# Moving the later input loads of a residual convolution block from SyncE's DMA queue to ScalarE's

## The chip, the cores and the metric

The kernel runs on all 8 cores of one Trainium2 chip, each core with its own images and its own five engines and 16 DMA engines. The time is the device time in microseconds of the slowest core. Three runs of the kernel before gave 166.78, 167.32 and 167.75 us; the median is 167.32.

## The reference

The input `x` is 32 images of 56 x 56 pixels with 512 channels, float32. The block computes, with each `bn` an affine normalisation by given mean, variance, scale and shift:

```python
h = group_conv1x1(x, w1, b1)            # 8 groups, 512 -> 128 channels
h = jax.nn.relu(bn(h, bn1))
h = channel_shuffle(h, 8)
h = bn(depthwise3x3(h, dw_w, dw_b), bn2)
h = bn(h, bn3)
h = bn(group_conv1x1(h, w2, b2), bn4)   # 8 groups, 128 -> 512 channels
return jax.nn.relu(x + h)
```

So every input value is read once and every output value written once: 25.69 MB in and 25.69 MB out per core.

## The kernel before, in words

Each core takes 4 images and cuts them into 18 chunks of rows: chunks 0, 1, 16 and 17 have 7 rows (784 KB), the other 14 have 14 rows (1568 KB). A chunk is loaded whole, channels in 4 slices of 128 on the partitions, into one of 12 slots of the ring `x_sb`. The output of a chunk is written over its input in the same slot and stored from there, so a slot can take a new chunk only when its store has landed. The semaphores `loaded[slot]` and `stored[slot]` tell of both.

TensorE computes the first convolution (`conv1`, L468) of a chunk straight from `x_sb`; ScalarE applies scale, bias and relu into `r_sb` (`relu_r`, L322). The depthwise 3x3 convolution is nine multiply-adds per group of one or two chunks: the centre tap by ScalarE for the first seven groups (`centre`, L332) and by VectorE after that (L405), the eight others by VectorE (`tap`, L417), four early ones and four late ones; the late ones also need the first rows of the next chunk. For each chunk and each of the 4 slices, ScalarE writes the residual input plus the last bias into a pair of PSUM banks (`seed`, L342), TensorE adds the second convolution to it (`conv2`, L480), and ScalarE takes the relu of it back to `x_sb` (`relu_x`, L348).

The order of all this on TensorE and ScalarE is one list, `TURNS`: the turns of output chunk j, four "x" turns, have between them the "r" turns of the chunks that are 3 to 6 ahead (`LEADS`). For j = 0 the list asks for the relu of chunk 3, for j = 9 for that of chunk 15, each ahead of the output work of its chunk. Both engines follow the list in order.

All DMAs are issued by SyncE, in one order: the constants, loads 0 to 2, the matrix `outer` (320 KB), loads 3 to 11, then for each chunk c its store (`store`, L252 to L254; one DMA up to chunk 8, two for chunks 9 to 16, four for chunk 17), and after the store of chunk c, from c = 1 on, the load of chunk c + 11 (L266, L267). A store waits for `out_ready` of ScalarE (L253). A load of chunk 12 or later first waits for the store of the chunk that had its slot, 12 chunks before (L248). ScalarE issues no DMA; its first instruction is the square root of the variances (L309), which waits for the constants.

Of the kernel before, what the change touches and what calls it, by code (L numbers as in the profile page):

```python
# [29 lines left out]
KC = C // P  # L30
# [23 lines left out]
N_CHUNKS, N_GROUPS = len(CHUNKS), len(GROUP_CHUNKS)  # L54

X_RING = 12
S_RING = 4
R_RING = 2
PAIRS = 4
SEEDS_AHEAD = 2  # L60

LEADS = [3] * 6 + [4] * 2 + [5] * 2 + [6] * 8
R_BEFORE = [0, 1]
# [17 lines left out]
def pixels(c):  # L81

    return (CHUNKS[c][2] - CHUNKS[c][1]) * W


def first_pixel(c):
    return CHUNKS[c][0] * H * W + CHUNKS[c][1] * W
# [10 lines left out]
def group_rows(g):  # L98

    first, last = CHUNKS[chunks_of(g)[0]], CHUNKS[chunks_of(g)[-1]]  # L100
    return first[0], first[1], last[2]
# [6 lines left out]
def last_group_of(image):  # L108
    return max(g for g in range(N_GROUPS) if group_rows(g)[0] == image)
# [23 lines left out]
def centre_turn(g):  # L133


    t = TURNS.index(("r", chunks_of(g)[-1]))
    return t + (t > TURNS.index(("x", 0)))


def store_parts(c):  # L140

    if c == N_CHUNKS - 1:
        return [(k, k + 1) for k in range(KC)]
    return [(0, KC)] if c < N_CHUNKS // 2 else [(0, KC // 2), (KC // 2, KC)]


def build(nc, x, consts, outer, out):
    ctx = ExitStack()
    with ctx:
# [3 lines left out]
        def sem(name):  # L153
            return ctx.enter_context(nc.semaphore(name))
# [22 lines left out]
        loaded = [sem(f"loaded{k}") for k in range(X_RING)]  # L177
        stored = [sem(f"stored{k}") for k in range(X_RING)]
# [22 lines left out]
        def dram(buf, c, lo=0, hi=KC):  # L201

            whole = buf[first_pixel(c) * C:(first_pixel(c) + pixels(c)) * C].rearrange("(p f) -> p f", p=P)
            return whole[:, lo * pixels(c):hi * pixels(c)]

        def on_chip(c, lo=0, hi=KC):
            return x_sb[:, c % X_RING, lo * pixels(c):hi * pixels(c)]

        def by_bank(ap):
            return ap.rearrange("p (h n) -> p h n", n=HALF)  # L210
# [5 lines left out]
        def pair(t):  # L216
            kind, n = TURNS[t]
            first = 2 * (t % PAIRS)
            return ps[:, first:first + pixels(n // KC if kind == "x" else n) // HALF, 0:HALF]

        def wait_for_pair(eng, t):

            if t >= PAIRS:
                kind, n = TURNS[t - PAIRS]
                eng.wait_ge({"r": r_ready, "x": out_ready, "w2": w2_ready}[kind], n + 1)

        def r_rows(image, lo, hi):
            return r_sb[:, image % R_RING, lo * W:hi * W]

        def s_of_group(g):  # L230
            return s_sb[:, g % S_RING, 0:sum(map(pixels, chunks_of(g)))]
# [6 lines left out]
        def tap_column(dr, dc):  # L238
            k = TAP0 + 3 * (dr + 1) + dc + 1
            return par[:, k:k + 1]  # L240

        @block.sync
        def _(sp):
            def load(c):
                if c >= X_RING:

                    before = range(c % X_RING, c, X_RING)
                    sp.wait_ge(stored[c % X_RING], 16 * sum(len(store_parts(b)) for b in before))  # L248
                sp.dma_start(on_chip(c), dram(x, c)).then_inc(loaded[c % X_RING], 16)  # L249

            def store(c):
                for lo, hi in store_parts(c):  # L252
                    sp.wait_ge(out_ready, c * KC + hi)  # L253
                    sp.dma_start(dram(out, c, lo, hi), on_chip(c, lo, hi)).then_inc(stored[c % X_RING], 16)  # L254

            sp.dma_start(const_sb[:, :], consts).then_inc(consts_in, 16)  # L256
            load(0)
            load(1)
            load(2)
            sp.dma_start(outer_sb[:, :], outer).then_inc(outer_in, 16)  # L260
            for c in range(3, X_RING):
                load(c)
            for c in range(N_CHUNKS):
                store(c)

                if 1 <= c and c - 1 + X_RING < N_CHUNKS:  # L266
                    load(c - 1 + X_RING)  # L267
            for slot in range(X_RING):
                sp.wait_ge(stored[slot], 16 * sum(len(store_parts(c)) for c in range(slot, N_CHUNKS, X_RING)))

# [34 lines left out]

        @block.scalar
        def _(act):
            act.wait_ge(sqrt_in, 1)
            nc.scalar.activation(sq_out[:, :], sq_in[:, :], ACT.Sqrt).then_inc(sqrt_done, 1)  # L309

            def copy_w2(t):
                act.wait_ge(w2_scaled, 1)
                nc.scalar.copy(w2_sb[:, :], ps[:, 2 * (t % PAIRS)]).then_inc(w2_ready, 1)  # L313

            def relu_r(t, c):
                image, lo, hi = CHUNKS[c]
                if c == 0:
                    act.wait_ge(bn1_ready, 1)
                if image >= R_RING:
                    act.wait_ge(tapped_late, N_LATE * (last_group_of(image - R_RING) + 1))  # L320
                act.wait_ge(c1_done, c + 1)  # L321
                nc.scalar.activation(by_bank(r_rows(image, lo, hi)), pair(t), ACT.Relu, bias=bias1,  # L322
                                     scale=scale1).then_inc(r_ready, 1)

            def centre(g):
                if g == 0:
                    act.wait_ge(taps_ready, 1)
                    act.wait_ge(beta_ready, 1)
                if g >= S_RING:
                    act.wait_ge(c2_done, KC * GROUP_CHUNKS[g - S_RING][1])  # L330
                act.wait_ge(r_ready, GROUP_CHUNKS[g][1])
                nc.scalar.activation(s_of_group(g), r_rows(*group_rows(g)), ACT.Identity, bias=beta,  # L332
                                     scale=tap_column(0, 0)).then_inc(centred_act, 1)

            def seed(t, u):
                c, k = u // KC, u % KC
                if u == 0:
                    act.wait_ge(bias4_ready, 1)
                    act.wait_ge(banks_open, 2 * PAIRS)
                wait_for_pair(act, t)  # L340
                act.wait_ge(loaded[c % X_RING], 16 * (c // X_RING + 1))  # L341
                nc.scalar.activation(pair(t), by_bank(on_chip(c, k, k + 1)), ACT.Identity,  # L342
                                     bias=bias4[:, k:k + 1]).then_inc(seeded, 1)

            def relu_x(t, u):
                c, k = u // KC, u % KC
                act.wait_ge(c2_done, u + 1)
                nc.scalar.activation(by_bank(on_chip(c, k, k + 1)), pair(t), ACT.Relu).then_inc(out_ready, 1)  # L348

            for t, (kind, n) in enumerate(TURNS):  # L350
                ahead = TURNS[t + SEEDS_AHEAD] if t + SEEDS_AHEAD < len(TURNS) else ("", 0)
                if ahead[0] == "x":
                    seed(t + SEEDS_AHEAD, ahead[1])
                if kind == "r":
                    relu_r(t, n)
                elif kind == "x":
                    relu_x(t, n)
                else:
                    copy_w2(t)
                for g in CENTRES_BY_ACT:  # L360
                    if t == centre_turn(g):
                        centre(g)
# [189 lines left out]
```

## Time and profile before

| | value |
|---|---|
| median of three runs | 167.32 us |
| span of the profiled execution, slowest core (7) | 165.2 us |
| time of the profiled execution outside its span | not recorded; the median lies 2.1 us above the span |
| spans of the 8 cores | 158.2 to 165.2 us |
| busy TensorE, VectorE, ScalarE | 79%, 77%, 77% of the span |
| busy DMA engines, queue q1 | 95.1% |
| moved | 26.11 MB read, 25.69 MB written, 314 GB/s over the span |

The profile is of one execution, on its slowest core. The span goes from the first to the last instruction of that core. Busy shares are averages over stages with different limits. The landing of a DMA is when its semaphore has come in.

### The profile page before, as it was taken

The page shows a single profiled execution, that of the slowest core. Times are in us where ns is not written, and L with a number is a line of the kernel's source. Part 1 is how long each engine was busy: PE and PEld are TensorE (multiplying, and loading weights), DVE is VectorE, ACT ScalarE, POOL GpSimd, SP SyncE. Part 2 cuts the span into 40 slices and gives each one's busy share as a digit, 9 for nine tenths or more (in the row PEclk, how much of TensorE's full clock was granted, in tenths as well). Part 3 has the DMA queues.
Part 4 walks back from the last instruction along what each step waited for, and adds up shares of the span by engine and source line. Part 5 has one row for each costly group of instructions (what it writes and reads, how often), then busy time and mean ns, then how long its engine had stood idle before and what let it go on. Part 6 is the DMA issues. An engine that isn't in the chain of part 4 may idle for free.

```text
span 165.2 us, 1624 instructions; the slowest of 8 cores (158.2 to 165.2 us)
## 1 busy us (share of the span) xinstructions
PE 129.7 (79%) x528; PEld 54.8 (33%) x528; DVE 126.4 (77%) x136; ACT 127.2 (77%) x172; POOL 5.7 (3%) x19
## 2 busy tenths in 40 slices
PE   6171967799898895959189399599999999998910
PEld 2010422235343352525035135254344444443300
DVE  2419689999999999999999999999797199900000
ACT  3033469989999998869637739699999999999920
POOL 2200800000000000000000000000000000000000
PEclk9999999999999999999978969999999999999985
DMA  4999999999999997999999999999999999999990
GB/s 59 264 321 347 319 319 355 334 337 346 328 336 337 330 400 185 252 246 310 310 286 343 362 273 359 296 366 286 425 358 332 340 346 351 355 351 357 355 359 29
DMA packets 7063, 51.89 MB, mean 314 GB/s; under 512 B 784, under 2 KB 1424, under 8 KB 4368
## 3 DMA queue, kind: packets, MB, share of 16 engines
q1 hardware_dynamic: 7056, 51.80, 95.1%
q8 instruction: 4, 0.07, 0.2%
q14 instruction: 3, 0.02, 0.1%
HBM read 26.11 MB, written 25.69 MB: 314 GB/s over the span
## 4 chain that ended last, share of the span: by engine, by line
DMA 53%; ACT 25%; issue 8%; PE 7%; SPq 2%; ACTq 0%
DMA out<-x_sb 33%; DMA x_sb<-x 20%; ACT ps L342 17%; ACT x_sb L348 6%; PE ps L480 4%; PE ps L468 3%; ACT r_sb L322 1%; SPq L249 1%; SPq L260 1%; ACT s_sb L332 0%; SPq L256 0%; ACTq L341 0%; ACTq L321 0%
## 5 line engine op out<-in xcount | busy, mean ns | idle before, releaser
L417 DVE SCALAR_TENSOR_TENSOR s_sb<-r_sb,const_sb,s_sb 128x770 f32<-128x770 f32 (+11 forms) x112 | 118.9, 1122 | 9.2 <-ACT s_sb L332 6.2
L480 PE MATMUL ps<-s_sb,w_sb 128*128 128x392 f32 x256 | 96.7, 517 | 6.3 <-ACT ps L342 4.0
L480 PEld LDWEIGHTS ps<-s_sb,w_sb 128*128 128x128 f32 x256 | 45.5, 193 | 58.9 <-ACT ps L342 19.9
L342 ACT ACTIVATE ps<-x_sb,work_sb 128x784 f32<-128x784 f32 (+1 forms) x72 | 64.7, 898 | 0.0
L348 ACT ACTIVATE x_sb<-ps 128x784 f32<-128x784 f32 (+1 forms) x72 | 56.8, 801 | 3.0 <-PE ps L480 3.0
L468 PE MATMUL ps<-x_sb,const_sb 128*32 128x392 f32 x256 | 29.1, 573 | 20.2 <-DMA x_sb<-x 20.2
L322 ACT ACTIVATE r_sb<-ps,work_sb 128x784 f32<-128x784 f32 (+1 forms) x18 | 17.1, 949 | 25.8 <-PE ps L468 25.8
L468 PEld LDWEIGHTS ps<-x_sb,const_sb 128*32 128x32 f32 x256 | 6.9, 117 | 38.7 <-DMA x_sb<-x 25.5
L405 DVE TENSOR_SCALAR s_sb<-r_sb,const_sb,work_sb 128x784 f32<-128x784 f32 (+2 forms) x7 | 5.2, 744 | 5.6 <-PE ps L480 5.6
L332 ACT ACTIVATE s_sb<-r_sb,work_sb,const_sb 128x784 f32<-128x784 f32 (+2 forms) x7 | 8.0, 1140 | 0.2
L487 PE MATMUL ps<-zeros 1*128 1x512 bf16 x8 | 3.6, 626 | 1.3 <-POOL zeros L284 1.3
L301 POOL TENSOR_SCALAR diagonal<-outer_sb,work_sb 128x128 f32<-128x128 f32 x4 | 3.0, 763 | 9.4 <-DMA outer_sb<-outer 9.4
L378 DVE TENSOR_SCALAR sq_in<-const_sb 128x7 f32<-128x7 f32 x1 | 0.2, 170 | 2.9 <-DMA const_sb<-consts 2.9
L487 PEld LDWEIGHTS ps<-zeros 1*128 1x128 bf16 x8 | 1.0, 136 | 3.0 <-issue 1.7
L458 PEld LDWEIGHTS ps<-diagonal,outer_sb 128*128 128x128 f32 x8 | 1.4, 246 | 1.5 <-issue 1.3
L309 ACT ACT_TABLE_LOAD x1 | 1.3, 1283 | 0.7 <-PEq L538 0.7
L458 PE MATMUL ps<-diagonal,outer_sb 128*128 128x128 f32 x8 | 1.8, 354 | 0.1
L309 ACT ACTIVATE sq_out<-sq_in 128x7 f32<-128x7 f32 x1 | 0.2, 208 | 1.1 <-DVE sq_in L378 1.1
L313 ACT COPY w_sb<-ps 128x512 f32<-128x512 f32 x1 | 0.6, 573 | 0.0
L284 POOL MEMSET zeros<- 1x512 bf16 x1 | 0.5, 514 | 0.3 <-POOLq L538 0.3
L388 DVE TENSOR_SCALAR newton<-newton 128x7 f32<-128x7 f32 x2 | 0.3, 170 | 0.1
L304 POOL TENSOR_TENSOR work_sb<-work_sb,const_sb 128x4 f32<-128x4 f32 x1 | 0.4, 385 | 0.1
(24 smaller groups left out, 4.6 us busy)
## 6 DMA issues: line engine op xcount, KB each, us to landing
x_sb<-x SPq DMA_DIRECT2D x14, 1568.0 KB, 24.3
out<-x_sb SPq DMA_DIRECT2D x16, 784.0 KB, 14.3
out<-x_sb SPq DMA_DIRECT2D x7, 1568.0 KB, 16.8
x_sb<-x SPq DMA_DIRECT2D x4, 784.0 KB, 8.4
out<-x_sb SPq DMA_DIRECT2D x2, 392.0 KB, 6.2
out<-x_sb SPq DMA_DIRECT2D x4, 196.0 KB, 3.9
outer_sb<-outer SPq DMA_DIRECT2D x1, 320.0 KB, 14.3
const_sb<-consts SPq DMA_DIRECT2D x1, 85.5 KB, 2.1
```

What stands on the lines that cost most here:

```text
L249: sp.dma_start(on_chip(c), dram(x, c)).then_inc(loaded[c % X_RING], 16)
L301: nc.gpsimd.tensor_scalar(diagonal[:, k], ident, scale4[:, k:k + 1], None, ALU.mult)\
L322: nc.scalar.activation(by_bank(r_rows(image, lo, hi)), pair(t), ACT.Relu, bias=bias1, scale=scale1).then_inc(r_ready, 1)
L332: nc.scalar.activation(s_of_group(g), r_rows(*group_rows(g)), ACT.Identity, bias=beta, scale=tap_column(0, 0)).then_inc(centred_act, 1)
L342: nc.scalar.activation(pair(t), by_bank(on_chip(c, k, k + 1)), ACT.Identity, bias=bias4[:, k:k + 1]).then_inc(seeded, 1)
L348: nc.scalar.activation(by_bank(on_chip(c, k, k + 1)), pair(t), ACT.Relu).then_inc(out_ready, 1)
L405: nc.vector.tensor_scalar(s_of_group(g), r_rows(*group_rows(g)), tap_column(0, 0), beta, ALU.mult, ALU.add).then_inc(centred_dve, 1)
L417: nc.vector.scalar_tensor_tensor(dst, rows(r_rows(image, lo + dr, hi + dr), dc), tap_column(dr, dc), dst, ALU.mult, ALU.add).then_inc(done, 1)
L458: last = nc.tensor.matmul(ps[:, 2 * (t % PAIRS), k * P:(k + 1) * P], outer_sb[:, P + k * P:P + (k + 1) * P], diagonal[:, k], start=(k == 0 ...
L468: last = nc.tensor.matmul(bank(t, h)[2 * MID * k:2 * MID * (k + 1)], w1_sb[:, k], x_sb[:, c % X_RING, at:at + HALF], start=True, stop=True)
L480: last = nc.tensor.matmul(bank(t, h), w2_sb[:, k * P:(k + 1) * P], s_of(c, h * HALF, (h + 1) * HALF), start=False, stop=True, skip_group_c ...
L487: nc.tensor.matmul(ps[:, b], zeros[0:1, 0:P], zeros[:, :], start=True, stop=True).then_inc(banks_open, 1)
```

## The change

SyncE issues the constants, loads 0 to 5 with `outer` in between, and then only stores. ScalarE issues loads 6, 7 and 8 after its square root, and load c + 9 after the last relu (`relu_x`) of chunk c. For loads 12 to 17 the wait for the store of the slot's earlier chunk moves with the load to ScalarE. Slots, semaphores, sizes and the order of everything else stay.

```diff
+LOADS_BY_SP = 6
...
         def _(sp):
             def load(c):
-                if c >= X_RING:
-
-                    before = range(c % X_RING, c, X_RING)
-                    sp.wait_ge(stored[c % X_RING], 16 * sum(len(store_parts(b)) for b in before))
                 sp.dma_start(on_chip(c), dram(x, c)).then_inc(loaded[c % X_RING], 16)
...
-            for c in range(3, X_RING):
+            for c in range(3, LOADS_BY_SP):
                 load(c)
             for c in range(N_CHUNKS):
                 store(c)
-
-                if 1 <= c and c - 1 + X_RING < N_CHUNKS:
-                    load(c - 1 + X_RING)
...
         def _(act):
+            def load(c):
+                if c >= X_RING:
+                    before = range(c % X_RING, c, X_RING)
+                    act.wait_ge(stored[c % X_RING], 16 * sum(len(store_parts(b)) for b in before))
+                act.dma_start(on_chip(c), dram(x, c)).then_inc(loaded[c % X_RING], 16)
+
             act.wait_ge(sqrt_in, 1)
             nc.scalar.activation(sq_out[:, :], sq_in[:, :], ACT.Sqrt).then_inc(sqrt_done, 1)
...
+            for c in range(LOADS_BY_SP, LOADS_BY_SP + 3):
+                load(c)
             for t, (kind, n) in enumerate(TURNS):
...
                 elif kind == "x":
                     relu_x(t, n)
+                    c = n // KC + LOADS_BY_SP + 3
+                    if n % KC == KC - 1 and c < N_CHUNKS:
+                        load(c)
```

## Rows read from the trace of the kernel before

**Rows 1.** The page: busy time per engine, the data queue, the chain by engine.
```profile
PE 129.7 (79%) x528; PEld 54.8 (33%) x528; DVE 126.4 (77%) x136; ACT 127.2 (77%) x172; POOL 5.7 (3%) x19
...
q1 hardware_dynamic: 7056, 51.80, 95.1%
...
DMA 53%; ACT 25%; issue 8%; PE 7%; SPq 2%; ACTq 0%
```

**Rows 2.** Spans and granted clocks of the cores.
```profile
core 4: 164.1 us, clock 0.959
...
core 6: 159.8 us, clock 0.970
```

**Rows 3.** Stretches, core 7, last row core 6; last columns PEclk, DMA share, GB/s.
```profile
1.00:30.00 29.00, 17.90 (x90) 5.83 (x91) 18.82 (x41) 13.45 (x22) 5.24 (x15) 1.00 0.94 294
30.00:60.00 30.00, 27.36 (x148) 11.42 (x147) 29.64 (x26) 29.52 (x38) 0.00 (x0) 1.00 0.99 341
62.50:65.00 2.50, 0.59 (x9) 0.10 (x1) 2.50 (x3) 2.50 (x4) 0.00 (x0) 1.00 0.58 133
65.00:115.00 50.00, 39.56 (x159) 18.95 (x160) 49.44 (x36) 36.07 (x46) 0.00 (x0) 0.93 1.00 306
115.00:120.00 5.00, 5.00 (x20) 2.04 (x20) 3.79 (x5) 5.00 (x8) 0.00 (x0) 1.00 1.02 418
120.00:160.00 40.00, 36.77 (x95) 15.47 (x93) 19.66 (x29) 37.89 (x56) 0.00 (x0) 0.99 1.01 352
...
65.00:115.00 50.00, 43.26 (x176) 20.81 (x176) 49.44 (x36) 40.18 (x52) 0.00 (x0) 0.93 1.00 334
```

**Rows 4.** SyncE's timeline: start us, length us, line, operation, count.
```profile
3.86 10.31 SPq L249 DMA_DIRECT2D x_sb<-x  x9
28.90 6.48 SPq L254 DMA_DIRECT2D out<-x_sb  x2
62.27 0.34 SPq L249 DMA_DIRECT2D x_sb<-x  x1
```

**Rows 5.** TensorE's timeline: conv1 on chunks 3, 15, 16; conv2 on chunk 5.
```profile
22.13 1.52 PE L468 MATMUL ps<-x_sb,const_sb 128*32 128x392 f32 x16 [1.52 <-DMA x_sb<-x]
...
64.90 5.53 PE L480 MATMUL ps<-s_sb,w_sb 128*128 128x392 f32 x16 [1.91 <-DVE s_sb L417]
...
105.02 1.52 PE L468 MATMUL ps<-x_sb,const_sb 128*32 128x392 f32 x16 [1.74 <-DMA x_sb<-x]
...
111.95 0.87 PE L468 MATMUL ps<-x_sb,const_sb 128*32 128x392 f32 x8
```

**Rows 6.** ScalarE's timeline: square root; relu of chunk 3; ends of chunks 2, 4, 17.
```profile
3.10 0.21 ACT L309 ACTIVATE sq_out<-sq_in 128x7 f32<-128x7 f32 x1 [1.09 <-DVE sq_in L378]
...
23.73 1.00 ACT L322 ACTIVATE r_sb<-ps,work_sb 128x784 f32<-128x784 f32 x1 [1.27 <-PE ps L468]
...
44.34 0.83 ACT L348 ACTIVATE x_sb<-ps 128x784 f32<-128x784 f32 x1
...
61.84 0.91 ACT L348 ACTIVATE x_sb<-ps 128x784 f32<-128x784 f32 x1
...
157.60 0.50 ACT L348 ACTIVATE x_sb<-ps 128x392 f32<-128x392 f32 x1 [0.21 <-PE ps L480]
```

**Rows 7.** VectorE's timeline: taps from 21.08 (window 20 to 28) and from 84.45.
```profile
21.08 7.41 DVE L417 SCALAR_TENSOR_TENSOR s_sb<-r_sb,const_sb,s_sb 128x770 f32<-128x770 f32 x9 [0.43 <-ACT s_sb L332]
...
84.45 14.14 DVE L417 SCALAR_TENSOR_TENSOR s_sb<-r_sb,const_sb,s_sb 128x1540 f32<-128x1540 f32 x8
```

**Rows 8.** DMA issues by form: count, KB each, median us to landing.
```profile
out<-x_sb SPq DMA_DIRECT2D x7, 1568.0 KB, 16.8
...
const_sb<-consts SPq DMA_DIRECT2D x1, 85.5 KB, 2.1
```

**Rows 9.** DMA queues in the window 37 to 38 us: packets, MB, share.
```profile
q8 instruction: 1, 0.02, 5.7%
```

**Rows 10.** Stores of core 4 by line: the first and the last issue.
```profile
L254 SPq DMA_DIRECT2D out<-x_sb x29: 332/333/978, 29.8 to 159.7; - x29
```

## The prediction

> **What bounds the kernel now.** First the page's totals: PE, DVE and ACT are each busy 77 to 79% of the span, while the one DMA queue q1 fills 95.1% of the 16 DMA engines' time, and DMA makes 53% of the chain of waits [rows 1]. The cores come next: the two of a pair differ at the same clock, core 6 has 159.8 us beside core 7's 165.2, and core 4 164.1 [rows 2]. Then stretches of the slowest core, 7 [rows 3]: loads alone run at 341 GB/s (30 to 60), loads and stores mixed at 306 (65 to 115; 334 on core 6), stores alone at 352. A part of the low mixed rate is queueing: at 62.5 to 65 the DMA engines are 58% busy and move 133 GB/s, because SyncE had nothing else in the queue.
>
> SyncE's timeline shows why [rows 4]: its twelve loads are issued by 14.2 us, two stores at 28.9 and 35, then nothing until 62.27. It stands in front of load 12 until store 0 has landed, and store 0 stands behind 17.7 MB of loads. So loads 12 to 17 come late and TensorE waits for them [rows 5]: chunk 15's first matmul is at 105.02. From there ScalarE runs almost without a hole to 157.6 + 0.5 = 158.1 [rows 6]. VectorE is a third, hidden bound: its taps follow each other without a pause, the ones chunk 9 needs end at 95 us (below). Three things lie close together near 100 us: the landing of chunk 15, VectorE's taps, and all that ScalarE still has to do.
>
> **The change, part by part.** I follow one moment, the start of chunk 9's output work: after the 1.52 us of chunk 15's matmuls [rows 5], 106.5 now. From it to ScalarE's end are 158.1 − 106.5 = 51.6 us, of which the change touches nothing.
>
> *The first loads.* Chunks 6, 7, 8 (1568 KB each by the tile's size, together 4.82 MB) are issued by ScalarE after its square root, at 3.31 us [rows 6]; SyncE issues its fourth load only at 3.86 [rows 4]. Up to and with chunk 3, SyncE's list holds 85.5 + 784 + 784 + 1568 + 320 + 1568 KB = 5.23 MB. How two lists share the engines no row of before shows for data. The bounds: chunk 3 has none of the three ahead of it (its matmul stays at 22.13 [rows 5]) or all of them. Then it needs 10.05 MB: 8.5 by 30 us (29 × 0.294), the rest at 0.341 until 34.5 [rows 3], and 2.1 us to land, as the smallest load took [rows 8]: 36.6, a delay of 14.5 us. The nearest row: at 37 to 38 us one packet of q8, an instruction fetch, is served while q1 still holds some 20 us of loads [rows 9], so a second queue does not wait until the first is empty. If the two get equal halves, ScalarE's 4.8 MB are through before SyncE's 5.2 MB. I take the whole, 14.5 us.
> By the Trainium skill (DMA: Bandwidth & Descriptors, Queues, rings and completion order) each DMA engine goes round robin over its queues, packet by packet. By that rule the delay is the 14.5 us; by the row alone service in order of issue stays open, one or two chunks ahead, 4.7 to 9.4 us.
>
> *What the delay does to the engines.* ScalarE works without a hole from chunk 3's relu (23.73) to the end of chunk 4 (61.84 + 0.91 = 62.75) [rows 6]. This end moves by 14.5, plus five load issues in its stream at 0.34 us [rows 4], 1.7: to 79.0. VectorE had slack: it starts chunk 2's taps at 21.08 and does seven of the nine in 7.41 us, to 26.9, before the first tap that reads chunk 3, whose relu ended at 24.7 [rows 6, 7]. So it moves by 14.5 − 2.1 = 12.4. The taps for chunk 5 (TensorE waited for them until 64.90 [rows 5]) end at 77.3, hidden behind ScalarE's 79.0. Those for chunk 9 end with the sixth of the eight ops from 84.45 on, 84.45 + 6/8 × 14.14 = 95.1 [rows 7]; then 107.5. Of the three first issues on ScalarE each may take what nine took SyncE at that time, 10.31/9 = 1.15 us [rows 4]: behind them is the relu of chunk 0, which has to wait for its load anyway, and VectorE has pauses until 21 us, so I cost them nothing; without that cover it were 3.4 us.
>
> *The later loads.* ScalarE issues load c + 9 when chunk c is done. Chunks 0, 1, 2, 4 end now at 28.9, 35.0, 45.2, 62.75 [rows 4, 6], chunk 3 half-way between, and with the shift at 43.4, 49.9, 60.4, 69.5, 79.0. Chunks 5 and 6 follow at 6.93 us (chunk 15's first matmul to chunk 16's, one output chunk with one relu [rows 5]) and an issue: 86.3, 93.6. Each moment puts a load in one queue and a store, without a delay now, in the other: twice 2.41 MB, then 3.21. Nine first loads and constants, 13.3 MB, are served at 44.1, the next 4.8 MB at 58.7; then nothing until 60.4, 1.7 us lost. For the rate with two kinds in two queues the rows give 306 (mixed) and 418 (115 to 120, where the last load and stores overlap) [rows 3]. I take 330, next to core 6's 334, as the stretch with 133 weighs on core 7. Then a chunk's pair takes 9.73 us. Load 15 is issued at 93.6 behind the rest of load 14 and shares with stores 6 and 7; it is through after five pairs, at 109.1; matmul 111.2, chunk 9 starts at 112.7. ScalarE would be there at 79.0 + 4 × 6.93 + 1.4 = 108.1, VectorE at 107.5, so the load counts: 6.2 us later than 106.5. The reason lies in the even share: before, only stores 0 to 4 were ahead of load 15; now 0 to 6 are served beside it, 3.2 MB more, 9.7 us, of which the earlier flow gives 3.5 back.
>
> *The end.* ScalarE ends at 112.7 + 51.6 = 164.3. At 109.1, 17.8 of 51.9 MB are left, at 352 GB/s until 159.7, so the last stores meet an empty queue. Core 4 is such a case: last store issued at 159.7, span 164.1, 4.4 us [rows 2, 10] (7.1 on core 7). Span 168.7. The median of the runs shown, 167.32, lies 2.1 above the profiled span of 165.2; what lies around the span and the spread of runs are mixed in this; I add it: **170.8 us**, +2.1%. SyncE's removed waits are worth nothing by themselves, they were DMA time. ScalarE's new waits for stores: a whole store took 16.8 us to land [rows 8], so store 3 (69.5) is in at 86.3, before ScalarE asks at 93.6; no stop.
>
> **The rivals.**
> *A, faster.* SyncE's first loads are hardly delayed (order of issue, one chunk ahead, 1.61/0.341 = 4.7 us) and two queues overlap loads and stores well. Place: chunks 0 to 3, then the mixed stretch; it decides from a rate of some 338 on. VectorE moves by 2.6, chunk 9's taps to 97.7. 18.1 MB are through at 58.1; with 376, half-way from 334 to 418, five pairs end at 100.8, chunk 9 starts at 104.4, span 160.4, time 162.5; with 418 it is 158.2. For it: the 418. Against: before such slices come low ones (133), and two neighbours together had only 640 GB/s.
> The skill (same page, Issuing engines are not separate DMA queues) says that DMAs of several engines share the same 16 DMA engines and save only issue time; by it the rate stays at core 6's and A gives 167.9.
> *B, no difference.* The full delay, but 365 GB/s or more. Then ScalarE itself sets chunk 9, 108.1: ScalarE's end 159.7, span 164.1, time 166.2; it nears 168 at 350.
> *C, slower still.* Only 306 GB/s: five pairs in 52.5 us, chunk 9 at 116.5, time 174.6. Or ScalarE stops before a load since stores take over 24 us to land; relus, seeds and through them TensorE stand behind it, some 3 us: 174.
> *D, the change does not make a second queue.* Everything is served in order of issue; load 15 then stands ahead of store 6: the sum of A at 330, 168.4, less 4.9: 163.5 to 168.4.
>
> **How the numbers follow.** My case with 315 to 350 GB/s, 168.0 to 173.1: 0.47. C 0.15, B 0.14, A 0.16, D 0.08. A measurement can't tell less than 0.5% from no change, that is 166.5 to 168.2. Slower: 0.47 + 0.15, less the edge, 0.61; faster: most of A, a third of B, half of D, 0.23; same: 0.16. The range reaches over A's middle and C and leaves out one in ten at each side: 162 to 175; my case's own is 168.0 to 173.1.
>
> **What would show it.** Right: the first matmul on chunk 3 near 36.6; VectorE's unbroken taps from 33 us on; chunk 15's matmul near 111; two data queues in the DMA table; idle DMA near 60 us; the cores of a pair closer together. Wrong: chunk 3's matmul before 30 (A, D), over 350 GB/s between 65 and 110 (A, B), ScalarE idle before a load with a store as releaser (C).

## The result and the profile after

The changed kernel takes 174.17 us (median of four runs, 172.78 to 174.64) beside 167.05 us for the kernel before in the same rounds: a ratio of 1.041, 95% interval 1.034 to 1.048. It is slower, by twice what was forecast, inside the forecast range (162 to 175). In some executions of these kernels the cores of one die run slower or the whole is over 1.5% longer; the times in us are medians of all executions, the ratios leave such executions out. The profiled execution took 172.78 us; its slowest core, 1, has a span of 171.0.

The page of the changed kernel: DMA share and GB/s in 40 slices of 4.3 us, the data queues, and the chain by engine.

```profile
DMA  5999999999499999999999999999999656746676
GB/s 69 288 301 355 315 349 354 323 338 340 117 229 405 313 296 355 244 356 338 335 364 311 296 349 300 338 324 314 427 358 338 276 242 253 301 201 288 276 318 245
...
q1 hardware_dynamic: 5328, 34.14, 55.0%
q10 hardware_dynamic: 1728, 17.66, 34.2%
...
DMA 31%; ACT 28%; PE 15%; DVE 11%; issue 11%; SPq 2%; ACTq 0%; DVEq 0%
```

Where one queue filled 95.1% of the engines' time [rows 1], two now fill 55.0 and 34.2, 89% together. The engines idle in two places: a notch at 43 us and the last 38 us, from 132 on. Their chain share fell from 53 to 31%: at the end the kernel waits for ScalarE, with little left to store.

TensorE's timeline of core 1: the first convolution on chunks 2, 3, 15, 16 and 17 (start us, length us, line, instruction; in brackets the idle time before and what ended it). The lines answer to [rows 5]; those are of core 7, the slowest before.

```profile
23.23 2.84 PE L473 MATMUL ps<-x_sb,const_sb 128*32 128x392 f32 x16 [7.81 <-DMA x_sb<-x]
36.11 2.84 PE L473 MATMUL ps<-x_sb,const_sb 128*32 128x392 f32 x16 [1.72 <-DMA x_sb<-x]
...
113.63 2.62 PE L473 MATMUL ps<-x_sb,const_sb 128*32 128x392 f32 x16 [2.31 <-DMA x_sb<-x]
122.20 0.87 PE L473 MATMUL ps<-x_sb,const_sb 128*32 128x392 f32 x8
128.69 0.87 PE L473 MATMUL ps<-x_sb,const_sb 128*32 128x392 f32 x8
```

Chunk 3 starts 14.0 us later than the 22.13 of before, chunk 15 8.6 us later than 105.02 (as means over the eight cores 14.5 and 10.9 us), and it still waits for its load. The issue of load 15 comes 20.9 us before that matmul, where before it came 14.9 us before it [rows 5]. SyncE's issue of load 15 in the kernel before, core 7, then, from ScalarE's timeline of the changed kernel, core 1, the same issue and ScalarE's last instruction:

```profile
90.13 0.34 SPq L249 DMA_DIRECT2D x_sb<-x  x1
...
92.68 0.33 ACTq L306 DMA_DIRECT2D x_sb<-x  x1
...
167.84 0.50 ACT L348 ACTIVATE x_sb<-ps 128x392 f32<-128x392 f32 x1 [0.21 <-PE ps L485]
```

ScalarE ends at 168.3, 10.2 us after the 158.1 of before [rows 6]. The stretches of core 1 (last columns: granted clock, DMA share, GB/s) answer to [rows 3]:

```profile
1.00:30.00 29.00, 9.50 (x40) 2.02 (x40) 11.64 (x33) 6.05 (x8) 2.38 (x10) 1.00 0.95 299
30.00:60.00 30.00, 23.94 (x121) 9.85 (x122) 22.07 (x23) 21.74 (x33) 4.38 (x6) 1.00 0.91 297
42.50:47.50 5.00, 4.84 (x25) 1.69 (x24) 5.00 (x6) 4.68 (x9) 0.00 (x0) 1.00 0.49 138
60.00:110.00 50.00, 43.96 (x205) 20.39 (x206) 49.69 (x32) 44.69 (x55) 0.00 (x0) 0.97 1.01 323
110.00:120.00 10.00, 7.69 (x31) 3.37 (x30) 9.86 (x9) 6.64 (x9) 0.00 (x0) 0.83 1.00 326
120.00:160.00 40.00, 39.78 (x119) 17.61 (x117) 33.48 (x43) 39.74 (x53) 0.00 (x0) 1.00 0.74 292
```

The mixed stretch is not slower than before (the kernel before, same stretch of its core 7):

```profile
60.00:110.00 50.00, 37.65 (x160) 17.64 (x159) 49.44 (x34) 36.07 (x46) 0.00 (x0) 0.93 0.97 300
```

Over the eight cores the means are 311 GB/s before and 322 now. So bytes move a little faster from 60 to 110 us and yet load 15 lands later: more bytes go ahead of it. From 1 us to 2.1 us before the matmul, the stretches add up to 8.53 + 10.23 + 42.9 × 0.300 = 31.6 MB before and 8.67 + 8.91 + 16.15 + 0.5 = 34.2 MB after. Loads 0 to 15 and the constants are 24.5 of these; so 7.1 MB of stores went ahead before and 9.7 after, 1.6 chunks more. How the queues shared is in the DMA view of core 1 (q10 is ScalarE's queue, q1 SyncE's; columns packets, MB, share of the engines' time). From 5 to 30 us both held loads:

```profile
q10 hardware_dynamic: 384, 4.42, 51.9%
q1 hardware_dynamic: 577, 3.87, 48.6%
```

The two byte counts are close by accident: ScalarE's first packets came only between 8 and 9 us, and many of SyncE's packets were small. From 20 to 25 us, before the 320 KB of `outer` in SyncE's queue had landed (29.2 us):

```profile
q10 hardware_dynamic: 122, 1.35, 74.9%
q1 hardware_dynamic: 123, 0.41, 25.5%
```

As many packets were served from each queue, and three times the bytes from the one with the larger packets. From 70 to 100 us q10 held loads and q1 stores:

```profile
q10 hardware_dynamic: 421, 4.82, 54.2%
q1 hardware_dynamic: 444, 4.97, 45.4%
```

Here the packets of both queues are of one size, so the bytes are even within 3% as well; the engines' time was 54 to 45.

### The profile page after: what moved, and what is told of

Read it like the earlier page. It is cut to its first block, busy times and chain, and to the rows that moved or that the text cites. A ratio compares the mean times of both kernels' runs of the same rounds, so it can differ in the third digit from the quotient of the medians.

```text
span 171.0 us, 1624 instructions; the slowest of 8 cores (168.6 to 171.0 us)
## 1 busy us (share of the span) xinstructions
PE 132.1 (77%) x528; PEld 55.7 (33%) x528; DVE 126.7 (74%) x136; ACT 127.3 (74%) x172; POOL 7.2 (4%) x19
## 3 DMA queue, kind: packets, MB, share of 16 engines
q10 hardware_dynamic: 1728, 17.66, 34.2%
## 4 chain that ended last, share of the span: by engine, by line
DMA 31%; ACT 28%; PE 15%; DVE 11%; issue 11%; SPq 2%; ACTq 0%; DVEq 0%
DMA x_sb<-x 31%; ACT ps L342 18%; DVE s_sb L422 11%; PE ps L485 10%; ACT x_sb L348 6%; PE ps L473 5%; ACT r_sb L322 2%; ACT s_sb L332 1%; SPq L246 1%; SPq L257 1%; SPq L253 0%; ACTq L341 0%; ACTq L306 0%; DVEq L429 0%
## 5 line engine op out<-in xcount | busy, mean ns | idle before, releaser
L485 PEld LDWEIGHTS ps<-s_sb,w_sb 128*128 128x128 f32 x256 | 45.5, 193 | 61.2 <-ACT ps L342 21.1
L473 PE MATMUL ps<-x_sb,const_sb 128*32 128x392 f32 x256 | 30.3, 593 | 21.3 <-DMA x_sb<-x 21.3
L463 PE MATMUL ps<-diagonal,outer_sb 128*128 128x128 f32 x8 | 2.8, 496 | 5.5 <-POOL diagonal L295 5.5
L295 POOL TENSOR_SCALAR diagonal<-outer_sb,work_sb 128x128 f32<-128x128 f32 x4 | 4.2, 1073 | 21.3 <-DMA outer_sb<-outer 21.3
L463 PEld LDWEIGHTS ps<-diagonal,outer_sb 128*128 128x128 f32 x8 | 2.0, 311 | 7.4 <-issue 6.6
L297 POOL TENSOR_TENSOR work_sb<-work_sb 128x4 f32<-128x4 f32 x1 | 0.7, 666 | 0.0
## 6 DMA issues: line engine op xcount, KB each, us to landing
x_sb<-x ACTq DMA_DIRECT2D x10, 1568.0 KB, 16.4
x_sb<-x SPq DMA_DIRECT2D x4, 1568.0 KB, 34.1
```

The costliest lines, as they stand in the source:

```text
L295: nc.gpsimd.tensor_scalar(diagonal[:, k], ident, scale4[:, k:k + 1], None, ALU.mult)\
L463: last = nc.tensor.matmul(ps[:, 2 * (t % PAIRS), k * P:(k + 1) * P], outer_sb[:, P + k * P:P + (k + 1) * P], diagonal[:, k], start=(k == 0 ...
L473: last = nc.tensor.matmul(bank(t, h)[2 * MID * k:2 * MID * (k + 1)], w1_sb[:, k], x_sb[:, c % X_RING, at:at + HALF], start=True, stop=True)
L485: last = nc.tensor.matmul(bank(t, h), w2_sb[:, k * P:(k + 1) * P], s_of(c, h * HALF, (h + 1) * HALF), start=False, stop=True, skip_group_c ...
```

## The experiments

Three theories stood at first. **S**: the delay of chunk 3 at the start costs the time. **D**: the later loads do, since they are issued nine chunks ahead instead of eleven and share with stores. **Q**: the second queue itself does, by its rate. In all tables "chunk 15" is the start of its first matmul, mean over the eight cores of the profiled execution (lowest to highest), "ratio" is that to the kernel before in the same rounds, with its 95% interval. The kernel before has 102.1 (98.3 to 105.5), the changed one 113.0 (111.0 to 114.9).

### One part alone: the first three loads

```diff
-            for c in range(3, X_RING):
+            for c in [3, 4, 5, 9, 10, 11]:
                 load(c)          # SyncE, the rest as before
+            for c in range(6, 9):    # ScalarE, at its first
+                act.dma_start(on_chip(c), dram(x, c)).then_inc(loaded[c % X_RING], 16)
```

> The kernel before, with one edit: loads 6, 7, 8 are issued by ScalarE at its first, SyncE keeps the rest in its old order (0 to 5, 9 to 11, then stores and loads 12 to 17). Theory S (start-up): the three loads in the second queue push chunk 3 back, its first matmul comes at 36 us instead of 22.1 and the whole compute chain moves by 12 to 14 us. The DMA engines stay full, because nine more megabytes of loads lie in SyncE's queue. So VectorE reaches chunk 9 at 107.5 instead of 95 and ScalarE's last stretch starts at 107 to 110 (before: 106.5, the changed kernel: 116): 168 to 171 us. Theory D (the later loads alone, through the even share and the hole at 43 us, make it slow; the start-up delay is covered by slack): 167 us, within 0.5% of before.

Measured 167.52 us, ratio 0.995 (0.991 to 0.998); chunk 15 at 108.5 (106.6 to 109.7). TensorE's timeline of core 1, chunks 3 and 15:

```profile
37.40 2.84 PE L470 MATMUL ps<-x_sb,const_sb 128*32 128x392 f32 x16 [4.43 <-DMA x_sb<-x]
...
109.66 1.52 PE L470 MATMUL ps<-x_sb,const_sb 128*32 128x392 f32 x16
```

The delay at the start is there in full, and chunk 15 no longer waits for its load (no bracket): the compute chain is later than the DMA, as S said. But the time is not 168 to 171. After chunk 15's start come ScalarE's 53.6 us (53.1 before), and then only 2.6 instead of 7.1 us until the end (163.3 to 165.9): its last stores meet an empty queue. S falls as the explanation of the 4%: the start-up delay alone costs nothing.

### The other part alone: the later loads

```diff
-LOADS_BY_SP = 6
+LOADS_BY_SP = 9
...
-            for c in range(LOADS_BY_SP, LOADS_BY_SP + 3):
-                load(c)
...
-                    c = n // KC + LOADS_BY_SP + 3
+                    c = n // KC + LOADS_BY_SP
```

> The changed kernel, with loads 6, 7, 8 back at SyncE (loads 0 to 8 in a row), ScalarE issues only load c + 9 after chunk c. Theory S: chunk 3's first matmul is back at 22 us, load 9 is issued at 29 us while the first loads still run, so there is no hole in the DMA at 43 us; most of the loss is gone: 166 to 169 us. Theory D: the stores now share evenly with loads 9 to 17 from 29 us on, chunk 15 lands at 109 or later, 170 us or more as in the changed kernel (174).

Measured 173.78 us, ratio 1.027 (1.018 to 1.037); chunk 3 at 21.9, chunk 15 at 111.4 (108.9 to 113.8). On core 2:

```profile
21.72 1.52 PE L471 MATMUL ps<-x_sb,const_sb 128*32 128x392 f32 x16 [0.56 <-DMA x_sb<-x]
...
113.48 2.84 PE L471 MATMUL ps<-x_sb,const_sb 128*32 128x392 f32 x16 [4.18 <-DMA x_sb<-x]
```

The head start of 14 us is gone by chunk 15. The part with the later loads carries most of the loss. That the two parts together (1.041) cost more than this one is likely, but the intervals overlap.

### Depth without a second queue

SyncE issues all, nine and then ten chunks deep (before: twelve at the start, then load c + 11 behind store c):

```diff
-            for c in range(3, X_RING):
+            for c in range(3, 9):          # ten deep: range(3, 10)
                 load(c)
             for c in range(N_CHUNKS):
                 store(c)
-
-                if 1 <= c and c - 1 + X_RING < N_CHUNKS:
-                    load(c - 1 + X_RING)
+                if c + 9 < N_CHUNKS:       # ten deep: c + 10
+                    load(c + 9)
```

> No second queue: SyncE issues loads 0 to 8, then for each chunk its store and then load c + 9. It has the changed kernel's depth of nine chunks, without ScalarE's queue and without the start-up delay. If the second queue as such (its even share between loads and stores) costs time, this is faster than the kernel with only the later loads on ScalarE by 2 us or more; if only depth and order of issue matter, the two agree within 1 us. By the sums of the prediction (330 GB/s, store 6 ahead of load 15) I expect 165 to 168 us. Chunk 15's first matmul near 105.

> One queue as before, ten chunks deep: SyncE issues loads 0 to 9, then each store and behind it load c + 10. Between the kernel before (load 15 behind stores 0 to 4) and the nine-deep one-queue kernel (behind stores 0 to 6, 177.4 us, first matmul on chunk 15 at 111 to 119): here it is behind stores 0 to 5. Theory H, in one queue the bytes ahead of load 15 decide: one store, 4.9 us, on each side, so chunk 15's first matmul at 107 to 113 and 171 to 174 us. If only the number of loads at the start matters, or the gap at 62 us, the time is not in the middle: under 170 or over 175 us.

| one queue, depth | stores ahead of load 15 | chunk 15 | us | ratio |
|---|---|---|---|---|
| before, 11 | 0 to 4 | 102.1 (98.3 to 105.5) | 167.31 | 1 |
| 10 | 0 to 5 | 109.8 (107.7 to 113.1) | 171.24 | 170.55 / 167.31 = 1.019, from two executions (170.81, 170.29), no interval |
| 9 | 0 to 6 | 115.1 (111.2 to 119.1) | 177.39 | 1.048 (1.036 to 1.060) |

The nine-deep expectation of 165 to 168 us was plainly wrong; it left out what two more stores ahead of load 15 cost. The two steps down in depth cost 7.7 and 5.3 us at chunk 15, and about 2 and 3% of the time, with a single queue and no start-up delay. Q falls: with the same depth of nine the two queues (1.027) are better than the one (1.048), although from 60 to 110 us the one queue moved 326 GB/s and the two 318 (means over the cores). In one queue depth is order, and order decides. From this came theory **L** for the next runs: what delays load 15 is the number of stores issued before it, also with two queues.

(The nine-deep kernel ran beside a median of 168.19 us for the kernel before; the table shows the 167.31 of the ten-deep one's rounds.)

### Depth with the second queue

```diff
-            for c in range(LOADS_BY_SP, LOADS_BY_SP + 3):
+            for c in range(LOADS_BY_SP, LOADS_BY_SP + 4):   # eight deep: + 2
                 load(c)
...
-                    c = n // KC + LOADS_BY_SP + 3
+                    c = n // KC + LOADS_BY_SP + 4           # eight deep: + 2
```

> The changed kernel, ten chunks deep instead of nine: ScalarE issues loads 6 to 9 at its first and load c + 10 after chunk c. Theory L (what delays load 15 is the number of stores that the engines serve before it: here stores 0 to 5 instead of 0 to 6, one chunk of 1.61 MB, 4.9 us, less): chunk 15's first matmul at about 109 instead of 112 to 114, time 168 to 171 us. Theory Q (the second queue itself, by slower mixing or by its start-up delay, costs the time, depth does not matter): 173 to 175 us as the changed kernel; chunk 3 comes still later, at 41 us.

> The changed kernel, eight chunks deep: ScalarE issues loads 6 and 7 at its first and load c + 8 after chunk c. Theory L: store 7 too is served before load 15, chunk 15's first matmul at 117 to 119, 178 to 180 us. Theory Q: the start-up delay is shorter (chunk 3 at 32 us), so 170 to 174 us, no slower than the changed kernel.

Ten deep: 174.5 us, ratio 1.035 (1.030 to 1.041), chunk 15 at 114.7 (112.9 to 116.2). Eight deep: 182.53 us, ratio 1.083 (1.076 to 1.090), chunk 15 at 119.7 (116.8 to 121.8). Eight went as theory L said. Ten did not by its matmul on chunk 15, but it did by its load: load 15 landed at 106.6 us (mean over the cores, 104.2 to 108.7) against 113.1 (111.2 to 115.1) in the changed kernel, 6.5 us earlier, and on none of the eight cores does the matmul on chunk 15 wait for it. Core 7: the issue of load 15 and its way to landing (16.4 us, so 107.1), then what stood behind ScalarE's wait in front of load 17.

```profile
90.66 0.34 ACTq L306 DMA_DIRECT2D x_sb<-x  x1
x_sb<-x ACTq DMA_DIRECT2D x1, 1568.0 KB, 16.4
...
109.44 0.92 ACT L342 ACTIVATE ps<-x_sb,work_sb 128x784 f32<-128x784 f32 x1 [2.87 <-DMA out<-x_sb]
...
110.42 5.91 PE L485 MATMUL ps<-s_sb,w_sb 128*128 128x392 f32 x12 [2.24 <-ACT ps L342]
116.25 1.52 PE L473 MATMUL ps<-x_sb,const_sb 128*32 128x392 f32 x16
```

What sets chunk 15 here is the compute chain. Its start is later still (chunk 3 at 38.7 us, mean), and ScalarE now stops in front of loads whose slots are not yet stored, 1.9 to 4.8 us in all on each core, 3.4 on core 7. The stretches of the same core:

```profile
1.00:30.00 29.00, 10.13 (x43) 2.60 (x43) 12.24 (x33) 6.05 (x8) 3.07 (x12) 0.99 0.97 303
30.00:60.00 30.00, 21.61 (x101) 8.85 (x101) 19.86 (x22) 18.56 (x30) 2.66 (x4) 0.79 0.99 328
60.00:105.00 45.00, 41.29 (x196) 18.16 (x194) 43.19 (x28) 41.34 (x51) 0.00 (x0) 0.96 1.00 315
```

To 2.1 us before the landing this is 8.8 + 9.8 + 14.2 = 32.8 MB, 8.3 of stores, where the changed kernel had 9.7: the tenth chunk is served before the sharing begins. The notch at 43 us is gone too (0.99 of the engines busy from 30 to 60). So this run doesn't tell how two queues share. A second theory, **H**, does not count what was issued before load 15 but what is out beside it: while both queues have work each gets half, however deep the loads are queued, so every store that is out delays the loads. The swapped kernels can tell H from L.

### Queues the other way round

All 18 loads by SyncE in order, twelve deep; ScalarE issues the stores, first right behind the relu that completes them, then one turn later.

```diff
             # SyncE
+            for c in range(3, N_CHUNKS):
+                load(c)
             # ScalarE, after relu_x(t, n); the second kernel does it for u = n - 1
+                    for lo, end in store_parts(c):
+                        if end == hi:
+                            act.wait_ge(out_ready, c * KC + hi)
+                            act.dma_start(dram(out, c, lo, hi), on_chip(c, lo, hi)).then_inc(stored[c % X_RING], 16)
```

> Queues the other way round: SyncE issues all 18 loads in order (12 to 17 after the store of their slot), ScalarE issues each store right after the relu that completes it. Twelve chunks deep, no start-up delay (chunk 3's first matmul at 22), stores start at 29 instead of 62 us. Theory S expects no hole in the DMA and a time of 163 to 167 us, at or below before. Theory D (two queues that share evenly make the loads late): stores 0 to 6 are served beside loads 9 to 15, chunk 15 no earlier than 109, 169 us or more.

> The swapped kernel (all loads on SyncE, stores on ScalarE), but ScalarE issues each store one output turn later, so that it does not stand until its own relu is done. Theory L: chunk 15's first matmul stays at 110 to 115, as stores 0 to 6 still go before load 15; what the swapped kernel (185 us) had above the changed one (174) came from ScalarE's stops in front of its stores, and goes: 173 to 177 us. If it stays above 182 us, the 11 us had another cause.

Right behind: 185.28 us, ratio 1.099 (1.091 to 1.106), chunk 15 at 112.9. One turn later: 172.29 us, ratio 1.023 (1.019 to 1.027), chunk 15 at 111.1 (108.8 to 113.8). Twelve deep and without a start-up delay, chunk 15 is where it is in the changed kernel, and on every core of both it waits for its load. This is where L falls and H holds. In the second kernel, core 1, load 15 was issued by 79.7 us, after stores 0 to 3 only (4.8 MB), and still took 31.4 us to land, behind the loads before it in its own queue and beside the stores. Up to 2.1 us before that 33.9 MB had moved, 9.4 of stores, as in the changed kernel: stores 4 to 6, issued from 81.19 on, were served beside it. The load's line, and the two queues from 85 to 109 us, q1 now with loads and q10 with stores:

```profile
x_sb<-x SPq DMA_DIRECT2D x1, 1568.0 KB, 31.4
...
q1 hardware_dynamic: 377, 3.83, 56.9%
q10 hardware_dynamic: 363, 4.15, 42.8%
```

The 13 us between the two kernels are ScalarE's stops for its own results. In the first of them, core 1, the seed behind the store waits for the relu before it (total us, times, longest us):

```profile
ACT ps L332 <- ACT x_sb L338: 9.9, 21, 0.5
```

With the stores one turn later this core has no such wait.

### Stores held back

In the swapped kernel, stores 0 to 5 are issued two chunks later and store 6 one; in the changed kernel, stores 0 to 6 one chunk later:

```diff
+HELD = {0: 2, 1: 2, 2: 2, 3: 2, 4: 2, 5: 2, 6: 1}      # swapped kernel, chunks of delay per store
```

```diff
-                    sp.wait_ge(out_ready, c * KC + hi)      # changed kernel
+                    sp.wait_ge(out_ready, c * KC + hi + (KC if c < 7 else 0))
```

> The swapped kernel with stores one turn later, and in addition stores 0 to 5 are held back until two more chunks are done and store 6 until one more is; the loads (SyncE, twelve deep) are as they were. Theory H (two queues with work share evenly, so every store that is out takes half the engines from the loads, however deep these are queued; what counts is which bytes are served before load 15 and whether VectorE and ScalarE keep up): fewer stores beside the loads until 85 us, chunk 15's first matmul at 100 to 106 instead of 109 to 114, time 163 to 168 us. Theory Q (mixing loads and stores from two queues lowers the rate, the order does not matter): 171 to 174 us, as without holding.

> The changed kernel; the only edit is that SyncE issues store c, for c up to 6, only when chunk c + 1 is done too. Depth, queues and start-up delay are those of the changed kernel. Theory H: one store less beside load 15, 1.6 MB less at half share at the end, chunk 15's first matmul 2.4 to 4.9 us earlier, at 108 to 111 (VectorE and ScalarE could do 107), time 169 to 172 us, unless ScalarE stops in front of loads 12 to 15, whose slots come free a chunk later. Theory Q: 173 to 175 us.

Swapped and held: load 15 landed at 102.0 (mean, 100.5 to 103.2) instead of 111.2 us, and chunk 15, no longer waiting for it on any core, came at 105.3 (102.4 to 107.9) instead of 111.1, as H said; but 171.97 us, ratio 1.015 (1.006 to 1.025), not 163 to 168, and its interval meets that of the swapped kernel without holding. Chunk 17 took the place of chunk 15, on core 7:

```profile
106.65 1.52 PE L469 MATMUL ps<-x_sb,const_sb 128*32 128x392 f32 x16
113.74 0.87 PE L469 MATMUL ps<-x_sb,const_sb 128*32 128x392 f32 x8
126.71 1.54 PE L469 MATMUL ps<-x_sb,const_sb 128*32 128x392 f32 x8 [6.12 <-DMA x_sb<-x]
```

Its load needs the slot of chunk 5, whose store had been held; TensorE stood 6.1 us before it, and VectorE 12.1 us behind TensorE:

```profile
141.22 0.48 DVE L406 TENSOR_SCALAR s_sb<-r_sb,const_sb,work_sb 128x392 f32<-128x392 f32 x1 [12.11 <-PE ps L481]
```

Held in the changed kernel: 173.76 us, ratio 1.030 (1.026 to 1.035), chunk 15 at 112.9 (109.1 to 115.8), no earlier than without, and load 15 landed at 112.1 instead of 113.1, where H wanted 2.4 to 4.9 us. Here the exception of the expectation came in: ScalarE stopped in front of loads, 2.4 to 6.2 us in all on each core, on core 4 for 4.8 us.

```profile
ACT ps L342 <- DMA out<-x_sb: 4.8, 1, 4.8
```

Load 15 was issued 1.4 us later and took 2.4 us less: holding stores costs in slots what it gives in share. The first kernel of the pair supports H; the second decides nothing.

### A version that beats both

Only one or two of the first loads go to ScalarE, everything else as before:

```diff
-            for c in range(3, X_RING):
+            for c in [3, 4, 5, 8, 9, 10, 11]:      # one load: 7 too
                 load(c)
+            for c in range(6, 8):                  # ScalarE, at its first; one load: range(6, 7)
+                act.dma_start(on_chip(c), dram(x, c)).then_inc(loaded[c % X_RING], 16)
```

> The kernel before with only load 6 issued by ScalarE at its first; SyncE keeps all others in the old order. With three such loads the kernel took 0.9947 of before. Theory L: bytes ahead of load 15 are those of before, and VectorE's chain moves by 4.8 - 2 = 3 us only, so chunk 15's first matmul is at 100 to 105 and the end is as in the three-load kernel or a little earlier: 165 to 168 us. A rival, that the three loads helped because the late compute let the last stores meet an empty queue: no gain over before, 167 to 169 us.

> The kernel before with loads 6 and 7 issued by ScalarE at its first, all others by SyncE in the old order; between the kernels with three such loads (0.9947 of before) and one (0.9975). Chunk 3's first matmul at 31 to 33 us, chunk 15's at 103 to 107, 166 to 168 us: 0.990 to 1.000 of before. Theory H sees no reason for more, since the bytes ahead of load 15 are the same in all of them; if the start-up delay cost time by itself, it would lie above the kernel with one such load.

| first loads on ScalarE | chunk 3 | chunk 15 | us | ratio |
|---|---|---|---|---|
| 1 (load 6) | 26.7 | 103.7 (100.2 to 105.7) | 167.62 | 0.998 (0.994 to 1.001) |
| 2 (6, 7) | 31.2 | 104.5 (102.8 to 106.2) | 166.10 | 0.993 (0.990 to 0.997) |
| 3 (6, 7, 8) | 36.5 | 108.5 (106.6 to 109.7) | 167.52 | 0.995 (0.991 to 0.998) |

With two, the kernel is 0.7% faster than before (0.3 to 1.0%) and beats both; three can't be told from two, and with one the gain can't be told from none. Chunk 3 moves by 4.5 to 5.4 us per load, one chunk at 341 GB/s is 4.7. Ten microseconds of delay at chunk 3 move chunk 15 by only 2.4. Core 1 of the kernel with two, stretches:

```profile
60.00:110.00 50.00, 45.70 (x210) 21.09 (x209) 49.65 (x31) 46.10 (x58) 0.00 (x0) 0.97 0.95 299
110.00:120.00 10.00, 10.00 (x41) 4.45 (x40) 9.86 (x9) 10.00 (x14) 0.00 (x0) 1.00 0.96 364
120.00:160.00 40.00, 37.35 (x96) 15.75 (x95) 29.19 (x40) 38.48 (x57) 0.00 (x0) 1.00 0.99 361
```

Here the mixed stretch has the rate of core 7 before, and the last 40 us have 361 GB/s beside its 352 [rows 3]; but over the cores this stretch has 313 to 361 now and 308 to 354 before, so it does not show where the gain comes from. Its cores lie within 159.5 to 164.2 us, those of before within 158.2 to 165.2. Why the delay makes the cores more alike was not tried.

## Why the prediction was right, and where not

The direction, the place and the order of magnitude were right; the size, +2.1% against a measured +4.1%, was half. By its own steps:

- *Chunk 3 behind the three loads, 14.5 us.* Forecast 36.6, measured 36.11 on core 1 and 35.8 as the mean. That a second queue is served at once was taken from one packet of another queue [rows 9]; it is now seen directly, but it is even in packets and not in bytes: 122 and 123 packets, 1.35 and 0.41 MB from 20 to 25 us. The rule of the Trainium skill (DMA: Bandwidth & Descriptors, Queues, rings and completion order), round robin by packet, agrees with these counts. Rivals A and D fall with chunk 3's start.
- *VectorE 12.4 us and ScalarE 16.2 us later.* ScalarE was to reach the end of chunk 4 at 79.0 and was there at 76.5 (load 13, which comes behind it, was issued at 76.70), 13.7 us later than before: the five load issues, counted at 1.7 us, cost it nothing visible. VectorE's centre op that was at 98.51 before is at 113.79 on core 1, 15.3 later instead of 12.4: chunk 3's matmuls took 2.84 us and not 1.52, and VectorE stood another 1.8 us before a centre op of ScalarE at 58.3. Both stayed ahead of load 15, so neither error reached the time. One sign of being right missed: the taps were to run unbroken from 33 us on; seven ran from 28.32, then VectorE stood 6.01 us for chunk 3's relu, and they ran on from 40.13.
- *The hole, 1.7 us near 60.* It came at 42.5, since the first nine loads were through before the first store: on core 1 138 GB/s over 5 us, a loss of 3 us at 341 (on cores 0, 3, 4 and 7 the same window has 247 to 275). The step took the end of the loads at 44.1 and load 9 at 43.4 as seamless. Load 9 was issued at 43.49, nothing moved from 44.0 to 45.5, and from 46 to 50 us core 1 had 198 GB/s. It is a mis-sized term. The ten-deep run, without the hole, had load 15 earlier and was no faster.
- *330 GB/s in the mixed stretch.* Measured 323 to 326: with 49 us of it, 1 us of the difference.
- *Chunk 9 at 112.7.* Measured 113.63 + 2.62 = 116.25: 2.4 from the load itself, and 1.1 because chunk 15's matmuls took 2.62 us and not 1.52; the granted clock of 110 to 120 us was 0.83, after a wait of 2.31 us for the load.
- *ScalarE's last stretch, 51.6 us.* 168.3 − 116.25 = 52.1. Right.
- *The tail, 4.4 us.* 2.7. The last stores did meet an empty queue, more so than on core 4 of before, and the cores of a pair did come closer together: at most 2.1 us apart, before 5.2 to 5.7.
- *Around the span, 2.1 us.* 1.8 in the profiled execution (172.78 − 171.0). The other three runs took 173.96 to 174.64 with 1.8 or 1.9 around their longest spans, so its own time was the lowest of the four, and part of the 3.4 us from 170.8 to 174.17 is that; 2.0 of them stand within the profiled execution, where the load (2.4), the slower matmuls (1.1) and ScalarE's stretch (0.5) are set off by the tail (−1.7) and what lies around the span (−0.3).
- *The price of the even share*: two more stores ahead of load 15, 3.2 MB, less 3.5 us. This was the core of the argument. By the byte sums 2.6 MB more went ahead, 34.2 MB in all, as in the forecast (34.1). What did not come is the 3.5 us that the earlier flow was to give back: up to the landing the mean rate is 310 GB/s both before and now, where the forecast had 315. That load 15 waits for stores served ahead of it the runs with one queue show by itself, at 5.3 to 7.7 us a store, more than the 4.9 of the sum; that two queues share evenly whatever was issued first the swapped kernels show.
- What the prediction did not see is which part of the change does it. It gave much of its length to the start-up delay, and that alone gave 0.995. The depth of nine, which it told only through the stores ahead of load 15, is the cause in one queue; in two queues a tenth chunk brought load 15 6.5 us earlier, but the compute chain was not there to use it.

Rival B's rate (365) did not come. Of C, the slow rate did not come and ScalarE's stop in front of a load did not either in the changed kernel; it did at ten deep and with held stores, up to 4.8 and 6.2 us on a core. In rate the two queues gained little or nothing, 322 and 318 GB/s against 311 and 326 with one (means over the cores, 60 to 110 us); the Trainium skill (DMA: Bandwidth & Descriptors, Issuing engines are not separate DMA queues) says that DMAs from several engines gain only issue time, and for the rate the trace agrees. For what is served first the runs differ from it: 1.048 with one queue and 1.027 with two at the same depth of nine.

What stays open: whether the start-up delay adds to the later loads' cost (1.041 against 1.027, intervals that overlap), why the two-load kernel's cores are more alike, and where its 0.7% comes from.

## What to carry to other kernels

In a kernel that DMA bounds, ask which bytes are served ahead of the last load that compute needs: a store that could wait is worth as much delay as its size over the rate. One queue keeps the order in which it was written, so deep prefetch holds stores back; a second queue has its packets served in turn as soon as they are issued, ahead of loads that were issued earlier. Before calling a load late, ask whether compute waits for it: in the ten-deep kernel it did not. Here a delay of 15 us at the start cost nothing, since the compute chain had slack against a later landing, and a store issued by the engine that computes it did better one operation later.

## What the runs showed of the hardware

Two queues with work share the DMA engines by packet: 122 and 123 packets but 1.35 and 0.41 MB in 5 us, and even bytes where the packets are alike (4.82 and 4.97 MB in 30 us). A load can be overtaken by stores issued after it in the other queue: issued by 79.7 us, it took 31.4 us to land. After the queues had run empty core 1 moved nothing for 1.5 us and then 198 GB/s over 4 us, against 352 over the next 10. Loads and stores mixed from two queues run at 318 to 322 GB/s, from one at 311 to 326 (means over the cores). An engine that waited for its own last result before it issued a DMA lost 13 us over 29 stores, 0.45 us each.
